# A metaformer block on eight cores: the broadcast of the depthwise taps in two transfers, and the bias table's DMAs begun by ScalarE

## What was changed

The broadcast of the taps to 97 partitions becomes two DMAs, one to partitions 0 to 95 and one to partition 96; VectorE waits for both. The sixteen DMAs of the bias table, issued until now by SyncE between two loads of pixels, are issued by ScalarE, after the load of the matrices and the load of the activation table and ahead of ScalarE's first computation. SyncE issues the loads of pixels for units 1 to 3 right behind the taps. Here C is 96 and KA is 97.

```diff
             sp.dma_start(rows[:, :, :], conv_rows).then_inc(s_rows, 16)
             load_pix(0)
-            sp.dma_start(dw_all[:, :, :].rearrange("p k o -> p (k o)"),
-                         bass.AP(dw_taps.tensor, 0, [[0, KA], [1, 3 * DY]])).then_inc(s_taps, 16)
-            load_pix(1)
-
-
-            for half in range(2):
-                for rn in range(WS):
-                    p0 = half * NP + rn * WS
-                    sp.dma_start(
-                        rel_rows[p0:p0 + WS, :, 0:REL_RUN],
-                        bass.AP(rel_table.tensor, rn * SIDE,
-                                [[1, WS], [SIDE * SIDE, HEADS], [1, REL_RUN]])).then_inc(s_rel, 16)
-            for u in range(2, XB):
+            for r0, r1 in ((0, C), (C, KA)):
+                sp.dma_start(dw_all[r0:r1, :, :].rearrange("p k o -> p (k o)"),
+                             bass.AP(dw_taps.tensor, 0, [[0, r1 - r0], [1, 3 * DY]])).then_inc(s_taps, 16)
+            for u in range(1, XB):
                 load_pix(u)
@@ ScalarE
             act.dma_start(mats[:, :], matrices).then_inc(s_mats, 16)
             nc.scalar.preload_act_table_set("natural_log_exp_and_others")
+            for half in range(2):
+                for rn in range(WS):
+                    p0 = half * NP + rn * WS
+                    act.dma_start(
+                        rel_rows[p0:p0 + WS, :, 0:REL_RUN],
+                        bass.AP(rel_table.tensor, rn * SIDE,
+                                [[1, WS], [SIDE * SIDE, HEADS], [1, REL_RUN]])).then_inc(s_rel, 16)
@@ VectorE
                     dve.wait_ge(s_wT, 1)
-                    dve.wait_ge(s_taps, 16)
+                    dve.wait_ge(s_taps, 16 * 2)
                     for i, dy in enumerate(PARTS):
                         fold(i, dy)
```

## The computation

```python
# x: (1, 96, 512, 512) f32; windows of 8 x 8 pixels, 6 heads of 16 channels
def block(x, ...):
    x = x + attention(layernorm_over_channels(x))
    t = to_tokens(x)
    t = t + ffn(layernorm(t))          # 96 -> 384 -> 96, 8-bit float operands
    return from_tokens(t, x)

def attention(x, qkv_w, qkv_b, dw_w, dw_b, proj_w, proj_b, temperature, rel_bias_table):
    xw = windows(x, 8)                                       # 4096 windows of (96, 8, 8)
    qkv = einsum('oi,bihw->bohw', qkv_w, xw) + qkv_b
    qkv = depthwise_conv_3x3(qkv, dw_w, padding='SAME') + dw_b
    q, k, v = split(qkv)                                     # each (6 heads, 16, 64)
    q, k = q * scale / norm(q * scale), k / norm(k)
    attn_ch = softmax(q @ k^T * temperature)                 # 16 x 16 per head
    attn_sp = softmax(q^T @ k + rel_bias_table[idx])         # 64 x 64 per head
    return proj_w @ ((attn_ch @ v) @ attn_sp) + proj_b
```

## The kernel as it stood

| | before |
|---|---|
| time, median of 3 (lowest to highest) | 1336.24 us (1334.92 to 1369.39) |
| the profiled execution | 1336.09 us, span of the slowest core 1334.4 us |
| spans of the eight cores | 1326.7 to 1334.4 us |
| mean granted TensorE clock | 0.971 to 0.972 |
| busy share of the span | PE 91%, DVE 75%, ACT 59%, POOL 22% |
| chain that ended last | PE 83%, ACT 5%, issue 4%, DMA 3% (`dw_all<-dw_taps`), DVE 3% |

### Its profile

How to read it: one execution, slowest core, us unless ns; L and a number is a source line. 1 busy time by engine, 2 the same in 40 slices (tenths; PEclk the granted TensorE clock), 3 DMA queues, 4 the chain that set the end, 5 groups by cost and what they waited for, 6 DMA issues and landing times.

```text
span 1334.4 us, 54824 instructions; the slowest of 8 cores (1326.7 to 1334.4 us)
## 1 busy us (share of the span) xinstructions
PE 1211.2 (91%) x20550; PEld 784.9 (59%) x20550; DVE 1004.8 (75%) x3152; ACT 787.5 (59%) x1487; POOL 289.2 (22%) x586
## 2 busy tenths in 40 slices
PE   0089999999999999999999999999999999999774
PEld 0056666666666666666666666666666666666442
DVE  1447888888888888878888888888888788888651
ACT  0144666666666666667665666666666666666433
POOL 1101212222122212221222212221222122221102
PEclk9999999999999999999999999999999999999855
DMA  2312222222222222222222222222222222222100
GB/s 57 85 49 59 65 63 54 66 67 69 61 56 66 70 65 52 64 70 68 53 64 66 69 57 59 66 72 66 50 66 69 69 49 66 67 57 56 37 19 18
DMA packets 127126, 80.03 MB, mean 60 GB/s; under 512 B 87249, under 2 KB 110001, under 8 KB 126769
## 3 DMA queue, kind: packets, MB, share of 16 engines
q1 hardware_dynamic: 126626, 75.97, 22.4%
q10 hardware_dynamic: 240, 0.57, 0.2%
HBM read 27.25 MB, written 12.58 MB: 30 GB/s over the span
## 4 chain that ended last, share of the span: by engine, by line
PE 83%; ACT 5%; issue 4%; DMA 3%; DVE 3%; SPq 1%; DVEq 0%; ACTq 0%; POOLq 0%
PE conv_ps L1015 16%; PE conv_ps L1016 15%; PE wide_ps L1119 8%; PE conv_ps L1018 6%; PE wide_ps L1061 5%; PE conv_ps L1039 5%; PE wide_ps L1085 4%; PE conv_ps L1146 4%; PE conv_ps L1052 4%; PE wide_ps L1138 4%; PE wide_ps L1072 3%; DMA dw_all<-dw_taps 3%; ACT att_sb L436 3%; PE wide_ps L1164 3%; PE turn_ps L1099 2%
## 5 line engine op out<-in xcount | busy, mean ns | idle before, releaser
L1015 PE MATMUL conv_ps<-xa,conv_a 128*128 128x448 f16 (+2 forms) x1152 | 399.2, 347 | 4.8 <-DVE xb L878 4.3
L1016 PE MATMUL conv_ps<-xb,conv_b 128*128 128x448 f16 (+2 forms) x1152 | 397.4, 345 | 0.4 <-issue 0.4
L956 POOL TENSOR_SCALAR xn<-xp,ln_r,ln_nb 128x96 f32<-128x96 f32 x256 | 107.6, 435 | 944.9 <-DVE ln_nb L613 944.9
L404 ACT ACTIVATE p_sp<-wide_ps 128x512 f32<-128x512 f32 x192 | 100.8, 598 | 208.5 <-PE wide_ps L1061 208.5
L1015 PEld LDWEIGHTS conv_ps<-xa,conv_a 128*128 128x128 f16 x1152 | 112.0, 97 | 110.0 <-issue 21.9
L1016 PEld LDWEIGHTS conv_ps<-xb,conv_b 128*128 128x128 f16 x1152 | 112.7, 98 | 101.5 <-issue 22.1
L956 POOL TENSOR_SCALAR xn<-x_pix,ln_r,ln_nb 128x96 f32<-128x96 f32 x256 | 106.1, 426 | 82.0 <-DVE ln_nb L613 82.0
L799 DVE TENSOR_REDUCE z_sp<-p_sp 128x24 f32<-128x1536 f32 x64 | 111.5, 1742 | 0.0
L1052 PE MATMUL conv_ps<-mats,xn 128*96 128x128 f32 x512 | 69.7, 278 | 42.6 <-POOL xn L956 42.6
L1119 PE MATMUL wide_ps<-u_sb,aT_ch 96*96 96x64 f32 x1024 | 102.5, 255 | 3.6 <-ACT p_sp L404 1.9
L1119 PEld LDWEIGHTS wide_ps<-u_sb,aT_ch 96*96 96x96 f32 x1024 | 95.4, 170 | 17.3 <-issue 17.3
(11 more groups left out here) (115 smaller groups left out, 2306.6 us busy)
## 6 DMA issues: line engine op xcount, KB each, us to landing
xp<-x_pix SPq DMA_DIRECT2D x64, 192.0 KB, 4.1
kx<-kn SPq DMA_DIRECT2D x384, 32.0 KB, 2.0
xc<-x_chan SPq DMA_DIRECT2D x64, 192.0 KB, 2.8
out<-o_sb SPq DMA_DIRECT2D x64, 192.0 KB, 2.8
v_sb<-qv_sb SPq DMA_DIRECT2D x64, 64.0 KB
v_sb<-v_sb SPq DMA_DIRECT2D x256, 16.0 KB
v_sb<-kv_sb SPq DMA_DIRECT2D x64, 64.0 KB
xr<-xa SPq DMA_DIRECT2D x128, 28.0 KB, 1.9
```

The costliest lines, as they stand in the source:

```text
L404: nc.scalar.activation(p_sp[:, s % 2, r, :, :, :].rearrange("p w a n -> p (w a n)"), wide_ps[:, r, :], ACT.Exp).then_inc(done["p_sp"], 1)
L956: nc.gpsimd.tensor_scalar(xn[i - 1][:, j, :], src(j), ln_r[:, i - 1, j:j + 1], ln_nb[:, i - 1, j:j + 1], ALU.mult, ALU.add).then_inc(done[ ...
L1015: mm(dst, conv_a[:, dy + 1, cols(dx)], shifted(xa), start=(k == 0), stop=False)
L1016: mm(dst, conv_b[:, dy + 1, cols(dx)], shifted(xb), start=False, stop=False)
```

## On the chip

New time over old: 0.9766, so faster.

The changed kernel takes 1304.29 us (median) where the kernel before took 1335.95 us in the same comparison: a ratio of 0.9766, 95% interval 0.9754 to 0.9778, or 31.7 us less. A few executions of the kernels in this document ran 2 to 13% longer, with lower granted clocks on the cores of one die; the medians include them, the ratios do not. The profiled execution took 1305.8 us, with spans of 1298.9 to 1304.2 us on the eight cores.

What follows compares the result with a forecast made beforehand. The prediction took the first fold's wait for the taps' transfer to bound the start: the fold moves from 46.5 to 14.5 us, 32 us less, taking about 1336 us to 1304 us, range 1299 to 1319.

Steps and rivals of the forecast that it cites:

- What bounds the start: Set-up: VectorE, idle 33.45 us, waits for the taps; first fold moves from 46.54 to about 14.5 us, 32 us less.
- Why the taps were slow: Taps' transfer: 97 rows in one piece, 982 KB, crawl through one DMA engine at 30 GB/s; 96 rows spread over all.
- When the taps land: Start: loads of about 2.5 MB at 200 to 270 GB/s take 9 to 12 us; taps land at 12 to 14 us.
- ScalarE's sixteen issues: Ahead of ScalarE's copy of wT: issues from 2.8 us end at 10 to 13 us, copy at 13 to 16 us.
- Why SyncE's issues were slow: SyncE's sixteen bias-table issues: 30.03 us, median 2.14 us against one of 0.43 us, read as queues filled by slow taps.
- The feared case: ScalarE's sixteen issues keep 30.03 us from many small rows; fold at 33.5 us, about 1323 us; within 2% had chance 0.2.
- The rest shifted as it is: Everything after the first fold: moves earlier unchanged with it, so 32 us less there takes about 1336 to 1304 us.

Runs made afterwards that it cites:

- second profiled execution: The changed kernel run again with no edit, on the chip of the follow-up runs: 1304.88 us, ratio 0.9765 to the kernel before.

## Review

### Why the prediction was right

The main cause: the broadcast of the taps to 97 partitions in one DMA sent its 97 rows of 10,368 bytes one after another, 386 ns apart, 38.5 us in all. VectorE's first fold (its first product with the taps) waited for the last of them, and so did the preparation of the first pixels behind it and everything that TensorE does after its first transposes. With 96 rows and one row as two transfers, up to 16 to 18 rows are under way at once and all are in place after 6.0 to 7.4 us. With that split alone, the bias table's DMAs left on SyncE, the kernel took 1304.09 us; with both parts of the change 1304.29 us, against 1335.95 us before.

- **What bounds the start.** The prediction took the taps as the one thing that the first fold waits for, from VectorE's 33.45 us of idle time. That held. The first fold moved from 45.8 to 13.7 us in the mean of the cores, 32.1 us, and the time fell by 31.7 us. The forecast had it move from 46.5 to 14.5 us. Each end was 0.7 to 0.8 us too late against these means (46.5 us was the slowest core alone), and in the difference the two cancel, which is luck.
- **Why the taps were slow.** From the flat 30 GB/s it read that one DMA engine carries them. The packets confirm a single file: a row takes 389 ns and the next starts 386 ns after the last. It also said that the count of rows is what matters. With the taps in two transfers of 94 and 3 rows the traffic fell to about 62 GB/s where it fell to 30 or 31 GB/s with 97 rows in one, and the kernel took 1319.13 us, about halfway. The Trainium skill has the rule, in "DMA: Bandwidth & Descriptors", section "Why a DMA increments its semaphore by 16 and not by 1": the number of engines is the largest up to 16 that divides the size of the slowest dimension on both sides. By that rule 97 rows get one engine, 94 get two and 96 get sixteen; the traces agree, with at most 2, 3 and 18 rows in flight (neighbours overlap a little at their ends, and rows of the small second transfer can be among them).
- **When the taps land.** It said 12 to 14 us, from 2.5 MB of loads at 200 to 270 GB/s. The last row ended at 11.6 to 13.2 us over the eight cores, and at 11.9 to 14.4 us in a second profiled execution; where the fold waited for the taps, it began 0.8 to 1.4 us later still. The rate was read well: while the taps came in, all loads together moved 211 to 242 GB/s. The bytes were not: 2.5 MB leaves out the bias table's sixteen DMAs, 0.34 MB, which run at the same time. That cost nothing, since the taps were through before the last of the other loads, which ended at 16.6 to 18.2 us.
- **ScalarE's sixteen issues.** It priced them at 0.63 us each, from 2.8 us (the end of the table load) on, ending at 10 to 13 us, with the copy of `wT`, the fold's other input, at 13 to 16 us. They began at 1.52 us, beside the table load, took 7.5 to 11.9 us over two profiled executions (0.47 to 0.75 each) and ended at 9.1 to 13.5 us. The copy came at 11.5 to 14.8 us (12.9 and 13.0 us in the means of the two), mostly earlier than forecast, and on 15 of 16 cores it waited for TensorE's transposes; behind the last issue it stood on one core alone. So the step by which these issues hold up the copy hardly took place, and that the first fold still fell near 14.5 us is in part luck.
- **Why SyncE's issues were slow.** It read their 30.03 us as queues filled by the slow taps. That the slow taps caused it is shown: with the split alone SyncE issues the same sixteen in 6.6 to 10.6 us. That they waited for room in a queue is a reading that no trace here shows directly.
- **What could have spoilt it.** The feared case was that the issues keep their 30 us because of their own small rows, for about 1323 us. It did not come. Even beside the slow taps, with the bias table's DMAs moved to ScalarE and the taps left in one transfer, ScalarE issued them in 15.3 to 17.0 us.
- **What stays as it was.** "The rest shifted as it is" was the step that carried the sum to the end, and it is the best supported: in five different kernels, with first folds at 13.3 to 47.8 us in the mean of the cores, the time less that first fold was 1290.1 to 1290.9 us.
- **What the prediction did not separate.** It did not say that the move to ScalarE brings nothing. With the move alone the kernel took 1338.5 us, 0.17% more than before (0.07 to 0.28%); on top of the split it makes no difference that can be measured (ratio to before 0.9765 with it and 0.9759 without it, intervals of 0.0031). The Trainium skill says in the same page, section "Issuing engines are not separate DMA queues", that DMAs begun by several engines run on the same 16 DMA engines and that only issue time is saved; the runs agree in that taking the sixteen issues from SyncE gained nothing.

### What to carry to other kernels

When a load lands late, divide its bytes by the time and look at how many rows (partitions) the transfer has. Here 97 rows in one transfer moved at a flat 27 to 31 GB/s, one row at a time; 94 rows went two at a time, and 96 up to 16 to 18 at a time. The extra row sent by itself cost little: the two issues took 0.8 to 0.9 us where the one took 0.34 to 0.43 us. Issues that look slow may only be held up by such a transfer, so mend the transfer before moving the issues to an engine that has work of its own.

### What the runs showed of the hardware that was not expected

- A row of 10,368 bytes takes 389 ns in the median when one or two are in flight, and 605 to 716 ns when 16 to 18 are. The broadcast became 5 to 6 times faster (38.5 us to between 6.0 and 7.4 us; up to 8.4 us in a second profiled execution), not 16 times. Other loads shared that stretch: all together moved 211 to 242 GB/s, eight to nine times the 27 GB/s of the single file.
- A transfer in a single file also holds up the issue of others. Behind the 97 rows SyncE needed 29.0 to 30.2 us for sixteen issues that take 6.6 to 10.6 us with the taps split, and with these issues moved to ScalarE its three next loads took 20.0 to 21.2 us to issue. ScalarE's issues were slowed too, to 15.3 to 17.0 us from 7.5 to 11.9 us.
- ScalarE began its DMAs at 1.52 us while its load of the activation table ran from 1.49 to 2.77 us: here the issues did not wait for that load.
